# Reordering the sampling of layer 0 and the convolution of layer 2 in a four-layer vision kernel

**Profiler page.** One profiled execution on the slowest core, in us unless ns is written; L12 is line 12 of the kernel. 1 busy time (PEld: TensorE's weight loads), 2 busy tenths in 40 slices (PEclk: granted clock), 3 DMA queues, 4 the chain that ended last, 5 costly groups with the idle time before them and its releaser, 6 DMA issues. The chain is left out here.

```text
span 700.4 us, 15293 instructions; the slowest of 8 cores (693.0 to 700.4 us)
## 1 busy us (share of the span) xinstructions
PE 596.7 (85%) x5514; PEld 517.5 (74%) x5514; DVE 509.1 (73%) x692; ACT 370.2 (53%) x522; POOL 388.3 (55%) x242
## 2 busy tenths in 40 slices
PE   6868989999998999999999996867887677788576
PEld 4538979999887999999999994635754455366365
DVE  3975999999999999999999975555735553262525
ACT  4275565568555666666666742536636333343234
POOL 2149989899987999999999970011011121001210
PEclk8779999999999999999999997788987567577677
DMA  8000000000000000000000002800000000710000
GB/s 253 30 1 1 2 2 1 1 2 1 2 1 2 2 2 1 3 1 2 1 2 1 2 2 70 290 1 1 1 15 1 2 4 3 229 71 2 2 1 15
DMA packets 2520, 18.00 MB, mean 26 GB/s; under 512 B 784, under 2 KB 1168, under 8 KB 1936
## 3 DMA queue, kind: packets, MB, share of 16 engines
q1 hardware_dynamic: 2448, 17.03, 7.5%
HBM read 16.77 MB, written 0.26 MB: 24 GB/s over the span
## 5 line engine op out<-in xcount | busy, mean ns | idle before, releaser
L666 PE MATMUL l_banks<-l_vs,l_wgt_t 128*128 128x88 f32 x2304 | 349.9, 260 | 9.7 <-DVE l_picked L898 9.1
L666 PEld LDWEIGHTS l_banks<-l_vs,l_wgt_t 128*128 128x128 f32 x2304 | 345.0, 192 | 14.4 <-issue 13.8
L648 PE MATMUL l_banks<-cst,l_wgt 128*128 128x128 f32 x1152 | 312.7, 273 | 2.7 <-POOL l_wgt L800 2.7
L800 POOL TENSOR_TENSOR l_wgt<-l_hx,l_hy 128x1024 f32<-128x1024 f32 x144 | 302.3, 2120 | 22.0 <-PE l_banks L648 18.3
L740 ACT ACTIVATE l_wgt_t<-l_banks 128x1024 f32<-128x1024 f32 x144 | 147.6, 1025 | 125.5 <-PE l_banks L666 121.7
L648 PEld LDWEIGHTS l_banks<-cst,l_wgt 128*128 128x128 f32 x1152 | 203.2, 177 | 3.9 <-issue 3.9
L898 DVE TENSOR_TENSOR l_picked<-l_banks,l_pick 128x704 f32<-128x704 f32 x144 | 126.8, 881 | 26.5 <-PE l_banks L666 26.5
L904 DVE TENSOR_REDUCE l_core<-l_picked 128x8 f32<-128x792 f32 x128 | 123.2, 963 | 0.0
L722 ACT ACTIVATE l_hx<-l_hx 128x768 f32<-128x768 f32 x48 | 40.3, 840 | 16.5 <-DVE l_hx L870 16.5
L870 DVE TENSOR_TENSOR l_hx<-l_om,cst 128x768 f32<-128x768 f32 x32 | 48.3, 1512 | 0.0
L727 ACT ACTIVATE l_hx<-l_hx 128x768 f32<-128x768 f32 x48 | 40.2, 837 | 0.3
(11 more groups left out here) (325 smaller groups left out, 842.1 us busy)
## 6 DMA issues: line engine op xcount, KB each, us to landing
bands<-in_bands SPq DMA_DIRECT2D x1, 6144.0 KB, 23.5
conv<-in_conv SPq DMA_DIRECT2D x1, 4096.0 KB, 18.6
late<-in_late SPq DMA_DIRECT2D x1, 2496.0 KB, 15.1
conv<-in_conv SPq DMA_DIRECT2D x1, 1024.0 KB, 6.2
cst<-in_cst SPq DMA_DIRECT2D x1, 876.5 KB, 10.1
x<-in_x SPq DMA_DIRECT2D x2, 256.0 KB, 3.6
early<-in_early SPq DMA_DIRECT2D x1, 344.0 KB, 5.3
rows<-in_rows SPq DMA_DIRECT2D x1, 344.0 KB, 7.5
```

Of the source, the lines that this page charges most:

```text
L648: last = pe.transpose(flip[n % 2][:, p, :], wgt[:, n % 3, p].rearrange("t r x -> t (r x)"), const(cst, "ident"))
L666: last = pe.matmul(val[n % 2][:, p, 0:SC], wgt_t[:, n % 2, p, :], vs[:, g].rearrange("p c k -> p (c k)"), start=True, stop=True)
L800: pool.tensor_tensor(wgt[:, n % 3], hx[:, i % 2, u * UP:(u + 1) * UP, :].unsqueeze(2).broadcast_to([P, UP, STRIP, W]), hy[:, i % 2, u * UP ...
```

**Old kernel.**

| what | value |
|---|---|
| median of three runs | 699.77 us |
| profiled execution's own time | 701.91 us |
| its span, slowest core (core 4) | 700.4 us |
| spans of the eight cores | 693.0 to 700.4 us |
| TensorE matmul busy | 596.7 us (85%) |
| VectorE busy | 509.1 us (73%) |
| GpSimd busy | 388.3 us (55%) |
| ScalarE busy | 370.2 us (53%) |

**Task.**

```python
# layer 0: deformable sampling, G = 16 groups, 9 points each, GC = 8 channels
offset = x1 @ off_w + off_b
m = softmax((x1 @ mask_w + mask_b).reshape(B, H, W, G, 9), axis=-1)
v = ((1-wy)*(1-wx))*gather(y0, x0) + ((1-wy)*wx)*gather(y0, x0+1) + (wy*(1-wx))*gather(y0+1, x0) + (wy*wx)*gather(y0+1, x0+1)
core = (v * m[..., None]).sum(points)
xh = xh + core @ out_w + out_b
# layer 2: attention in 8 x 8 windows, and a 9 x 9 convolution per channel of the values
attn = softmax(q*4 @ k.T + bias)
out = attn @ v
img = depthwise_conv(v, gaze_w, 9 x 9) + gaze_b
out = (out + img) @ proj_w.T + proj_b
```

**Patch.** In layer 0 the column distances are made in two pieces, both by VectorE. For the tiles from the third on the mask is divided by its total once, ahead of the sampling, and the sums of the groups are not divided afterwards. The steps that split late weights on VectorE are spread over more strips. In layer 2 the columns land in four banks, and the last batch (padding only) is a memset; the scores of a unit are issued three units ahead; the convolution's matmuls are dealt out so that they end in unit 4, and it is projected in unit 6. GpSimd masks all remaining keys first.

```diff
@@ Located.dve_steps
+        def shares():
+            dve.wait_ge(self.rtotal_ready, count)
+            dve.tensor_tensor(by_group, by_group, rtotal.unsqueeze(3).broadcast_to(list(by_group.shape)), ALU.mult).then_inc(self.share_ready, 1)
-        return [scaled, bounded, raised, rounded, row_in_strip, largest, less, sums, inverse]
+        return [scaled, bounded, raised, rounded, row_in_strip, largest, less, sums, inverse] + [shares] * part
...
-PIECES = 3
+PIECES = 2
@@ conv_layer
                 def flip_core(t, s):
-                    pe.wait_ge(normed, 2 * (t + 1))
+                    if t in Located.TILES[0]:
+                        pe.wait_ge(normed, 2 * (t + 1))
+                    else:
+                        pe.wait_ge(group_ready, 2 * (t + 1) * HG)
...
-                        elif u > 2:
+                        elif 2 < u < 3 + 2 * PIECES:
                             (size_x if u % 2 else hat_x)(i + 1, (u - 3) // 2)
...
-                def distance_x(i):
-                    at = (PIECES - 1) * PP
-                    pool.wait_ge(om_read, len(Located.TILES[0]) if part(i) == 1 else NT)
-                    pool.tensor_tensor(hx[:, i % 2, at:], points(om, i, 0, at, PP).unsqueeze(2).broadcast_to([P, PP, W]),
-                                       const(cst, "iota_x").unsqueeze(1).broadcast_to([P, PP, W]), ALU.subtract).then_inc(dx_last_ready, 1)
...
                 def masked(i):
                     pool.wait_ge(hd_ready, i + 1)
-                    pool.wait_ge(located.exp_ready, part(i))
+                    if part(i) == 1:
+                        pool.wait_ge(located.exp_ready, 1)
+                    else:
+                        pool.wait_ge(located.share_ready, 1)
...
-                    if u * UP % PP == 0:
-                        pool.wait_ge(hx_ready, i * PIECES + u * UP // PP + 1)
+                    pool.wait_ge(hx_ready, i * PIECES + ((u + 1) * UP - 1) // PP + 1)
...
                     if i + 1 < 2 * NT:
-                        if u == PIECES:
+                        if u == 3:
                             distance_y(i + 1)
-                        elif u == PIECES + 1:
-                            distance_x(i + 1)
...
-                others = dict(zip((1, 3, 5, 7, 8, 10, 12, HU + 10, HU + 12), located.dve_steps(dve, 1)))
-                others.update(... if n % HU in (1, 3, 5, 8))))
+                others = dict(zip((1, 3, 5, 7, 8, 10, 12, HU + 10, HU + 12, HU + 14), located.dve_steps(dve, 1)))
+                others.update(... if n % HU in (1, 4))))
...
-                for piece in range(PIECES - 1):
+                for piece in range(PIECES):
                     distance_x(0, piece)
...
-                    elif u == 1 and i:
+                    elif u == 1 and i and part(i - 1) == 1:
                         normalize_points(i - 1)
                     if i + 1 < 2 * NT:
                         if u in (0, 2):
                             distance_x(i + 1, u // 2)
-                        elif u == 4:
+                        elif u == 6:
                             which_strip(i + 1)
...
                 sum_group(2 * NT - 1, HG - 1)
-                normalize_points(2 * NT - 1)
@@ window_attention
-    BATCHES = XI // JX
-    DONE = (0, 5, 11, 17, 23, 28, 32, 32, 32)
+    BATCHES = (PAD + W) // JX
+    DONE = (0, 8, 13, 18, 23, 28, 32)
...
+        landing = [work[:, 0], work[:, 1], flip.rearrange("p h m -> p (h m)"), out_ps.rearrange("p a n -> p (a n)")]
...
-            return turned[...], work[:, b % 2].rearrange("p (i c) -> p i c", c=C)
+            return turned[...], landing[b % 4].rearrange("p (i c) -> p i c", c=C)
...
+                for u in range(EARLY_UNITS, UNITS):
+                    mask_pair(pool, kh, k, u, cst).then_inc(kh_ready, 1)
+                    if u == EARLY_UNITS:
+                        pool.memset(turned[:, :, BATCHES * JX:XI], 0.0).then_inc(edge_cleared, 1)
                 for u in range(UNITS):
-                    if u + EARLY_UNITS < UNITS:
-                        mask_pair(pool, kh, k, u + EARLY_UNITS, cst).then_inc(kh_ready, 1)
                     normalize(u)
...
                 def turn_columns(b):
-                    if b >= 2:
-                        pe.wait_ge(turned_read[b % 2], b // 2)
+                    if b >= 4:
+                        pe.wait_ge(turned_read[b % 2], b // 2 - 1)
...
-                turn_columns(0)
-                turn_columns(1)
+                for b in range(4):
+                    turn_columns(b)
                 scores(0)
-                for b in range(2, BATCHES):
+                for b in range(4, BATCHES):
                     turn_columns(b)
                     if b == 5:
                         scores(1)
+                scores(2)
+                convolve(DONE[0], DONE[1])
                 for u in range(UNITS):
-                    mid = DONE[u] + (DONE[u + 1] - DONE[u]) // 2
-                    if u + 2 < UNITS:
-                        scores(u + 2)
-                    convolve(DONE[u], mid)
-                    if u == UNITS - 2:
+                    flips(u)
+                    if u + 3 < UNITS:
+                        scores(u + 3)
+                    if u + 2 < len(DONE):
+                        convolve(DONE[u + 1], DONE[u + 2])
+                    elif u == len(DONE) - 2:
                         turn_conv()
-                    flips(u)
-                    convolve(mid, DONE[u + 1])
-                    if u == UNITS - 1:
+                    elif u == len(DONE) - 1:
                         project_conv()
+                    else:
                         project_mixed(range(0, NW // 2))
                     values(u)
@@ window_attention, VectorE
                     if b == 3:
                         before_exp(1)
-                after_exp(0)
+                    elif b == 5:
+                        after_exp(0)
@@ window_attention, ScalarE
                 exponentials(0)
-                for b in range(4, BATCHES, 2):
+                keep_columns(4)
+                exponentials(1)
+                for b in range(6, BATCHES, 2):
                     keep_columns(b)
-                exponentials(1)
```

More of the change, by code:

```diff
@@ L431, in __init__ @@
         self.top, self.total, self.rtotal = (ph.sb(s, [P, NT, G]) for s in ("top", "total", "rtotal"))
-        names = ("k_scaled", "k_bounded", "k_raised", "k_rounded", "row_ready", "top_ready", "less_top", "exp_ready", "total_ready", "rtotal_ready")
+        names = ("k_scaled", "k_bounded", "k_raised", "k_rounded", "row_ready", "top_ready", "less_top", "exp_ready", "total_ready", "rtotal_ready", "share_ready")
         (self.k_scaled, self.k_bounded, self.k_raised, self.k_rounded, self.row_ready, self.top_ready, self.less_top, self.exp_ready,
-         self.total_ready, self.rtotal_ready) = (ph.sem(s) for s in names)
+         self.total_ready, self.rtotal_ready, self.share_ready) = (ph.sem(s) for s in names)
     def views(self, part):
@@ L568, in conv_layer @@
         spare = [val[u][:, 0:BP, SC:SC + W] for u in range(2)]
-        names = ("dx_ready", "dx_last_ready", "abs_ready", "hx_ready", "dy_ready", "dabs_ready", "hd_ready", "hy_ready", "pick_ready",
+        names = ("dx_ready", "abs_ready", "hx_ready", "dy_ready", "dabs_ready", "hd_ready", "hy_ready", "pick_ready",
                  "wgt_ready", "flipped", "evacuated", "val_ready", "picked_ready", "group_ready", "normed",
                  "core_flipped", "core_evacuated", "mixed_ready", "added")
-        (dx_ready, dx_last_ready, abs_ready, hx_ready, dy_ready, dabs_ready, hd_ready, hy_ready, pick_ready,
+        (dx_ready, abs_ready, hx_ready, dy_ready, dabs_ready, hd_ready, hy_ready, pick_ready,
          wgt_ready, flipped, evacuated, val_ready, picked_ready, group_ready, normed,
@@ L717, in size_x @@
                     d = hx[:, i % 2, piece * PP:(piece + 1) * PP]
[L718 to L721, removed]
+                    act.wait_ge(dx_ready, i * PIECES + piece + 1)
                     act.activation(d, d, ACT.Abs).then_inc(abs_ready, 1)
@@ L803, in _ @@
                 distance_y(0)
-                distance_x(0)
                 for n in range(units):
@@ L915, in low_weights @@
                     dve.tensor_tensor(low, split.whole(late, m), high, ALU.subtract).then_inc(w_low, 1)
-                others = dict(zip((1, 3, 5, 7, 8, 10, 12, HU + 10, HU + 12), located.dve_steps(dve, 1)))
-                others.update((n, lambda m=m: low_weights(m)) for m, n in zip(range(split.count), (n for n in range(5 * HU, units) if n % HU in (1, 3, 5, 8))))
+                others = dict(zip((1, 3, 5, 7, 8, 10, 12, HU + 10, HU + 12, HU + 14), located.dve_steps(dve, 1)))
+                others.update((n, lambda m=m: low_weights(m)) for m, n in zip(range(split.count), (n for n in range(5 * HU, units) if n % HU in (1, 4))))
                 first = len(Located.TILES[0])
@@ L1328, in window_attention @@
```

(24 more changed lines are left out.)

**Forecast.** It took VectorE's evictions to limit layer 2's columns, the loop behind to be already dense, and VectorE's picks to hold up TensorE in the sampling. 699.8 - 4.5 - 1.5 - 0.5 = 693.3 us, range 688.5 to 700.5.

**Outcome.** The kernel now needs 3.3% less time.

The median is 676.36 us (674.89 to 676.83, four runs) against 699.86 us before (also four runs); the ratio is 0.9665, with a 95% interval of 0.9645 to 0.9684. So 23.5 us went, where 6.5 us had been predicted. All medians here are of runs in which neither die of the chip fell behind at a lower granted clock; the few slower runs, such as one of 712.52 us, are left out. The profiled execution's slowest core is core 4 again, with 675.2 us against 700.4 us.

What follows compares the result with a forecast made beforehand.

Steps and rivals of the forecast that it cites:

- the convolution would start 4.5 us sooner: Layer 2's attention, columns: four banks let evictions queue without round trips and one of five goes; 4.5 us gained.
- the loop behind it would gain 1.5 us: Layer 2's attention, convolution to its projection, 35.0 us: projection leaves the last unit, scores three units ahead; 1.5 us gained.
- the step that failed: Sampling: VectorE takes over GpSimd's 16 distances and gives up 12 of 16 scalings; 0.5 us gained.
- what VectorE takes over: Sampling: GpSimd's 16 distances move to VectorE, about half of its 48.3 us there, 24 us more.
- what it gives up: Sampling: VectorE drops 12 of 16 scalings of 1.06 us, 12.8 us less.
- a better order of it: Sampling: scaling and pick mask spread out behind the distances, longest pile-up no longer; the final 1.06 us scaling goes.
- all of TensorE's waits for picks: Sampling: TensorE was said to wait 9.1 us for VectorE's picks.
- The rival that the prediction named: Sampling: VectorE's net 11 us more all become TensorE waits, giving 705 us; chance of slower 0.13.

**Why the prediction was right on the attention and wrong on the sampling.**

The time fell by 23.5 us, from 699.86 to 676.36 us; the prediction had 6.5 us. **The main cause is in the sampling: VectorE was held up behind GpSimd, this time stood in the profile as VectorE's own work, and the change took most of it away (about 48 us of it before, 12 us after, by the estimate below).** The sampling went from 373.2 to 357.6 us, and with only the attention changed the kernel took 691.79 us, so that 15.4 us hang on the sampling's part.

**The attention: the size right, the reason in part.** The prediction said that the convolution would start 4.5 us sooner, since four banks take the round trips out of the evictions and VectorE makes one eviction less, and that the loop behind it would gain 1.5 us. On core 4 the first gained 5.2 us (18.5 to 13.3 us) and the second 1.7 us (35.0 to 33.3 us). With the attention changed alone the stage went from 66.0 to 58.2 us in the mean of the cores. The round trips are VectorE's waits for a batch from TensorE, before:

```profile
DVE l2a_turned L1487 <- PE l2a_work L1386: 4.0, 3, 1.3
```

After, VectorE has no such wait; with one eviction of 1.15 us less, that is about the 5.2 us. TensorE's own waits, from which the prediction set out, hardly fell: it stood idle 7.6 us of that stretch before and 6.0 us after. Its matmuls there got shorter, at a higher granted clock (columns: stretch, its length, busy us of TensorE, its weight loads, VectorE, ScalarE and GpSimd, granted clock, DMA share, GB/s), before and after:

```profile
535.50:553.99 18.49, 10.90 (x91) 7.69 (x90) 10.49 (x14) 7.95 (x11) 0.00 (x0) 0.59 0.00 1
519.60:532.93 13.33, 7.33 (x86) 5.69 (x85) 9.94 (x15) 7.83 (x12) 3.19 (x5) 0.85 0.00 1
```

What the banks, the batch left out and the clock gave of this, no run separates, nor what gave the loop its 1.7 us.

**The sampling: the step that failed.** The prediction counted what VectorE takes over, the third of the distances (to the columns of the next strip) that GpSimd had made, as half of the 48.3 us that two thirds took there, 24 us; and what it gives up as 12 scalings (the divisions of a strip's sums by the softmax's total) of 1.06 us, 12.8 us. So it saw VectorE's list grow by 11 us, and a better order of it just make up for that: 0.5 us. Both figures were times of operations that had been held. (It also took 9.1 us, one line of the waits, for all of TensorE's waits for picks; three lines together have 13.9 us.) VectorE took over the third, and its distances went from 48.3 to 50.0 us: 1.7 us and not 24 us. The masks, which mark the strip of rows that a pick takes and which stood in no term of the prediction's sum, went from 32.0 to 16.9 us. VectorE's busy time in the whole kernel fell from 509.1 to 481.9 us.

How much was held is read from the shortest of each kind, an estimate: 768 elements took 0.95 us at least, 1152 took 1.35 us, the mask 0.97 us, the scaling 0.23 us. By these, 48.3 + 32.0 + 17.0 = 97.3 us of distances, masks and scalings held 97.3 - (32 x 0.95 + 16 x 0.97 + 16 x 0.23) = 48 us of waiting before. After, with four scalings left (4.5 us), 50.0 + 16.9 + 4.5 = 71.4 us held 71.4 - (32 x 1.35 + 16 x 0.97 + 4 x 0.23) = 12 us. The third that VectorE took over comes to 32 x (1.35 - 0.95) = 13 us of work by the same figures, about half of the 24 us.

The timeline shows one such wait. Before, in unit 4 of a strip, VectorE and GpSimd:

```profile
352.50 0.96 DVE L904 TENSOR_REDUCE l_core<-l_picked 128x8 f32<-128x792 f32 x1
353.39 2.16 DVE L875 TENSOR_TENSOR l_pick<-l_strip,cst 128x792 f32<-128x792 f32 x1
355.47 0.28 DVE L882 COPY l_core_t<-l_banks 128x128 f32<-128x128 f32 x1
...
352.80 6.40 POOL L800 TENSOR_TENSOR l_wgt<-l_hx,l_hy 128x1024 f32<-128x1024 f32 x3 [0.27 <-POOL l_hy L791]
359.50 1.91 POOL L800 TENSOR_TENSOR l_wgt<-l_hx,l_hy 128x1024 f32<-128x1024 f32 x1 [0.31 <-PE l_banks L648]
```

The mask starts 0.6 us into a product of GpSimd that takes 1.91 us undisturbed, so that 1.3 us of that are left; 1.3 + 0.97 us is about the 2.16 us that it took. The product behind the mask is held in turn: the three products from 352.80 us on take 6.40 us together, and three take 5.66 us after, in unit 6:

```profile
342.87 0.97 DVE L901 TENSOR_REDUCE l_core<-l_picked 128x8 f32<-128x792 f32 x1
343.75 0.97 DVE L872 TENSOR_TENSOR l_pick<-l_strip,cst 128x792 f32<-128x792 f32 x1
...
338.19 5.66 POOL L800 TENSOR_TENSOR l_wgt<-l_hx,l_hy 128x1024 f32<-128x1024 f32 x3 [0.27 <-POOL l_hy L792]
344.46 2.04 POOL L800 TENSOR_TENSOR l_wgt<-l_hx,l_hy 128x1024 f32<-128x1024 f32 x1 [0.60 <-PE l_banks L652]
```

GpSimd's three products end at 343.85 us, and it then waits 0.60 us for TensorE to free its next buffer; the mask begins at 343.75 us, just as they end, and takes 0.97 us.

The same sum holds for every operation that met one of GpSimd's. On core 4 of the kernel before, each of the 16 masks took what was left of the product that GpSimd was running when the mask started, 0.16 to 1.61 us, plus 0.84 us, to within 0.01 us; each of 31 distances took such a rest plus 0.82 us, and each of 15 scalings plus 0.08 us. The one distance and the one scaling that met nothing took 0.95 and 0.23 us. A cause other than GpSimd, such as a clock or a memory, would not end with GpSimd's operation each time. No run took GpSimd's work away altogether. The Trainium skill, "SBUF — State Buffer", section "Who interferes with whom", says that a VectorE instruction with two SBUF inputs contends with a GpSimd instruction that reads SBUF, the loser standing for the whole of the other's instruction, and that one with a single SBUF input outside the two-port modes does not. By that rule the masks, distances and scalings can be held, and the picks and the sums that follow them cannot; the traces agree: the picks took 0.82 to 0.89 us and the sums 0.96 to 0.97 us before and after, the masks 1.01 to 2.45 us before.

**Which part of the change did it.** No part alone: three parts, which lean on each other. Taken back one at a time from the whole change, a third of the distances on GpSimd costs 8.2 us (684.53 us), the mask in unit 4 of a strip's nine, with the late weights (weights of later layers that VectorE splits meanwhile) moved out of its way to unit 6, 6.2 us (682.60 us), and the scalings 4.6 us (680.91 us), together 19.0 us of 15.4 us. Put in one at a time on top of the attention, the distances bring 2.8 us and the mask's slot 4.4 us; the scalings were not put in alone. Each of these differences is good to one or two us, as the intervals of the ratios are 0.2 to 0.3% wide to either side. Late weights put back into their old slots cost nothing (676.51 us). The picture that fits, but that no run shows by itself: while VectorE's list fills the 2.39 us that lie between two picks (in the last strip, with no other work), a wait taken off one operation is spent by the next; only when the list has room, the extra steps of a strip fit too. The two strips with the late weights took 51.6 us before and 45.2 us with the late weights in the same slots after. Where two long operations met in one unit, with the mask in unit 4 beside a late weight, all of the sampling's gain was lost: 692.82 us, and 373.2 us for the sampling.

**The rival that the prediction named**, 705 us, had VectorE's list grow by 11 us and all of it turn into waits of TensorE. It failed with the same figures. With the distances put on VectorE and nothing else of the sampling changed, the kernel got 2.8 us faster.

**What stays open.** The unchanged code behind the attention took 99.5 us before and 96.7 us after, 2.8 us that no step of the prediction foresaw; with only the attention changed it took 97.2 us. In layer 2's MLP the granted clock of core 4 stands at 0.50, that is 1.2 GHz, in both, and rises further afterwards in the kernel after. Windows before (columns: stretch, its length, busy us of TensorE, its weight loads, VectorE, ScalarE and GpSimd, granted clock, DMA share, GB/s):

```profile
610.00:615.00 5.00, 3.46 (x8) 2.09 (x7) 1.98 (x4) 3.51 (x5) 0.00 (x0) 0.50 0.94 360
615.00:620.00 5.00, 5.00 (x19) 4.06 (x19) 3.45 (x7) 3.98 (x7) 0.00 (x0) 0.75 0.12 52
```

and after:

```profile
588.00:593.00 5.00, 3.46 (x8) 1.94 (x7) 2.13 (x4) 3.36 (x5) 0.00 (x0) 0.50 1.00 387
593.00:598.00 5.00, 5.00 (x20) 3.59 (x19) 2.94 (x6) 4.11 (x7) 0.00 (x0) 0.93 0.08 34
```

In the kernel before this rest took 95.5 and 95.6 us on two cores, with a mean granted clock of 0.80 over it, and 100.6 to 100.9 us on the other six, at 0.68; with the attention alone, 96.5 to 98.0 us on all. So its length goes with the clock; why some cores keep the lower clock longer was not tried.

**What to carry to other kernels.**

Before pricing work that moves to or from VectorE, look at the shortest, the median and the longest of its operation and not at the mean: a mask of one shape took 1.0 or 2.1 us by what GpSimd was doing, and the profile books the wait as busy time with no idle time before it. Where GpSimd seldom pauses, take work off it so that it stops more often for the engine that paces the loop, and place VectorE's operations with two inputs in SBUF where GpSimd pauses. Parts of such a change must be tried together as well as one by one, since here the two that were tried alone brought 2.8 and 4.4 us, and all of them 15.4 us.

**What the runs showed of the hardware that was not expected.**

An operation of 64 elements on VectorE took 0.23 us at the end, with GpSimd idle, and 1.13 us in the median, in a place where GpSimd was always running. And half as much work again for VectorE cost no time: with the attention changed, and of the sampling only the distances put on VectorE, these went from 48.9 us for two thirds of the columns to 47.3 us for all, in 32 operations either way, since 1152 elements met GpSimd at a better moment (1.38 us in the median, 1.35 us undisturbed) than 768 had (1.74 us in the median, 0.95 us undisturbed).
